# A sandwich layer of attention and FFN: residual sums, offsets, refinement and weight loads in other steps

## The diff under test

In batches 1 to 6 the last two residual sums on GpSimd go from step 26, ahead of the third `times_reciprocal`, to step 29, behind the third `normalise`; in the last batch from step 27 to step 30. Their rows are sent at step 31 instead of 27, in the last batch behind its last `contexts_together`. The next batch's input normalisation on ScalarE (`X_NORM_AT`, the pieces with the offsets) and its transposes (`XT_AT`) get other steps, and the first refinement of a batch goes from step 11 to 13 where it was not there already. In the last batch the FFN's rows and gate and up weights are loaded from step 12 on instead of 14, the down weights from step 21 instead of 23, and `denominators_even` stands behind the maxima's rows on the queue.

```diff
@@ -291,8 +291,8 @@
 
 
     MAXIMA = NH * T
-    XT_AT = (12, 14, 15, 16)
-    X_NORM_AT = (7, 9, 13, 14)
+    XT_AT = (11, 12, 14, 16)
+    X_NORM_AT = (8, 9, 13, 15)
     Y_STATS_AT = (8, 16, 18, 19)
     X_STATS_AT = (2, 3, 4, 5)
     OTOTAL = 12
@@ -421,6 +421,7 @@
     turns.close()
     ffn = ffn_tiles(nc, ctx, B, S, H, I)
     DOWN_PARTS = 4
+    LOAD_AT, DOWN_AT = 12, 21
 
     shared = Shared()
     shared.ffn, shared.minus_half = ffn, minus_half
@@ -550,7 +551,7 @@
                         if b * STEPS + n:
                             sp.wait_ge(st_full, GH * (b * STEPS + n))
                         fill(b + later, g)
-                if n % 8 == 5:
+                if n % 8 == 5 and not last:
                     denominators_even(b * O + n // 8)
                 if n % 8 == 1 and b * O + n // 8 and not (last and n > 1):
                     contexts_together(b * O + n // 8 - 1)
@@ -560,6 +561,8 @@
                         max_rows(b + later, g)
                 if n % 8 == 1 and last and n > 1:
                     contexts_together(b * O + n // 8 - 1)
+                if n % 8 == 5 and last:
+                    denominators_even(b * O + n // 8)
                 if n == 6 and b:
                     load_residual(b, 0)
                     load_residual(b, 1)
@@ -568,7 +571,7 @@
                     load_residual(b, 3)
                     send_rows(b, 0)
                     send_rows(b, 1)
-                if n == (30 if last else 27) and b:
+                if n == 31 and b and not last:
                     send_rows(b, 2)
                     send_rows(b, 3)
                 j = job_at(STORE_AT, b, n)
@@ -577,25 +580,26 @@
                     sp.dma_start(jobs[j][1], w_out).then_inc(quant_out, 16)
                     if j + 2 < len(jobs):
                         load_raw(j + 2)
-                if n == 14 and last:
+                if n == LOAD_AT and last:
 
                     sp.wait_ge(side_free, side_at[("k", KC - 1), b] + 1)
                     sp.wait_ge(rot_free, rot_at[("x", T - 1), b] + 1)
                     sp.wait_ge(rows_out, T * 16)
                     sp.dma_start(ffn.x_rows[:], middle[1].rearrange("(t p) h -> p t h", p=P)).then_inc(ffn.x_in, 16)
                     sp.wait_ge(quant_out, len(jobs) * 16)
-                if n == 18 and last:
+                if n == LOAD_AT + 4 and last:
                     gate_s, up_s, down_s = ffn_scales
                     sp.dma_start(ffn.gs_in[:], gate_s.rearrange("(f p) -> p f", p=P), allow_slow_non_contiguous=True).then_inc(ffn.s_in, 16)
                     sp.dma_start(ffn.us_in[:], up_s.rearrange("(f p) -> p f", p=P), allow_slow_non_contiguous=True).then_inc(ffn.s_in, 16)
                     sp.dma_start(ffn.ds_rows[:], down_s.partition_broadcast(P)).then_inc(ffn.s_in, 16)
-                if last and 15 <= n < 15 + 2 * KC:
-                    name, c = ("gate", "up")[(n - 15) // KC], (n - 15) % KC
-                    rows, dst = ((gate_d, ffn.gate_q), (up_d, ffn.up_q))[(n - 15) // KC]
+                if last and LOAD_AT < n <= LOAD_AT + 2 * KC:
+                    which, c = divmod(n - LOAD_AT - 1, KC)
+                    name = ("gate", "up")[which]
+                    rows, dst = ((gate_d, ffn.gate_q), (up_d, ffn.up_q))[which]
                     sp.dma_start(dst[:, c, :], rows[c * P:c * P + P, :]).then_inc(ffn.w_in[name], 16)
-                if last and 23 <= n < 23 + DOWN_PARTS:
+                if last and DOWN_AT <= n < DOWN_AT + DOWN_PARTS:
                     part = ffn.F // DOWN_PARTS
-                    blocks = slice((n - 23) * part, (n - 23) * part + part)
+                    blocks = slice((n - DOWN_AT) * part, (n - DOWN_AT) * part + part)
                     sp.dma_start(ffn.down_in[:, blocks, :], down_d.rearrange("(f p) h -> p f h", p=P)[:, blocks, :]).then_inc(ffn.w_in["down"], 16)
                 if n == 18 and b + 2 < B:
                     sp.wait_ge(rot_full, rot_at[("x", T - 1), b + 1] + 1)
@@ -605,6 +609,8 @@
             turn(b, False)
         turn(B - 1, True)
         contexts_together(B * O - 1)
+        send_rows(B - 1, 2)
+        send_rows(B - 1, 3)
         load_residual(B, 0)
         load_residual(B, 1)
 
@@ -747,7 +753,7 @@
                 if last and n == 27:
                     pool.wait_ge(ffn.ln_step["in"], AGGR)
                     pool.tensor_tensor(ffn.norms["in"]["rstd"][:], ffn.norms["in"]["varpe"][:], minus_half[:], ALU.pow).then_inc(ffn.ln_rstd["in"], 1)
-                if n == (27 if last else 26) and b:
+                if n == (30 if last else 29) and b:
                     add_residual(b, 2)
                     add_residual(b, 3)
                 if n == (28 if last else 26):
@@ -887,7 +893,7 @@
                     side_high(before[1], before[0], side_at[before])
                 inverted = {2: b * O - 1, 12 if last else 10: b * O, 20: b * O + 1, 28 if last else 26: b * O + 2}.get(n, -1)
                 turned = {2: b * O - 1, 12 if last else 10: b * O, 21: b * O + 1, 28 if last else 26: b * O + 2}.get(n, -1)
-                refined = {3: b * O - 1, 13 if last else 11: b * O, 22: b * O + 1, 29 if last else 27: b * O + 2}.get(n, -1)
+                refined = {3: b * O - 1, 13: b * O, 22: b * O + 1, 29 if last else 27: b * O + 2}.get(n, -1)
                 act.wait_ge(pv_done, PV0 + b * STEPS + n - 1)
                 for j in range(GH):
                     act.wait_ge(st_full, b * (GH * STEPS) + GH * n + j + 1)
```

## The program it belongs to

```python
def _L0_attn_ref(hidden_states, Wq, bq, Wk, bk, Wv, bv, Wo, bo):
    ...
    scale = 1.0 / jnp.sqrt(jnp.float32(HEAD_DIM))
    q = _split_heads(hidden_states @ Wq + bq)
    k = _split_heads(hidden_states @ Wk + bk)
    v = _split_heads(hidden_states @ Wv + bv)
    scores = jnp.einsum('bhqd,bhkd->bhqk', q, k) * scale
    probs = jax.nn.softmax(scores, axis=-1)
    ctx = jnp.einsum('bhqk,bhkd->bhqd', probs, v)
    b, h, s, d = ctx.shape
    ctx = ctx.transpose(0, 2, 1, 3).reshape(b, s, h * d)
    return ctx @ Wo + bo

def _L0_ffn_ref(x, gate_w, up_w, down_w, gate_scale, up_scale, down_scale):
    def _quantized_matmul(x, w, scale):
        wq = w.astype(jnp.float8_e4m3fn).astype(x.dtype)
        y = jnp.einsum('bsi,io->bso', x, wq)
        return y * scale
    gate = jax.nn.silu(_quantized_matmul(x, gate_w, gate_scale))
    up = _quantized_matmul(x, up_w, up_scale)
    fuse = gate * up
    return _quantized_matmul(fuse, down_w, down_scale)

# x: 8 x 512 x 512, 32 heads of 16, inner width 1536, all float32
x = x + _layernorm(_L0_attn_ref(_layernorm(x, axis=-1), Wq, bq, Wk, bk, Wv, bv, Wo, bo), axis=-1)
x = x + _layernorm(_L0_ffn_ref(_layernorm(x, axis=-1), gate_w, up_w, down_w, gate_s, up_s, down_s), axis=-1)
```

## The kernel as it stood

| | |
|---|---|
| time, median of three runs (lowest to highest) | 1581.19 us (1579.67 to 1581.88) |
| the profiled execution: its time, its span | 1580.35 us, 1578.3 us |
| TensorE busy in the span | 1487.7 us (94%) |
| VectorE, ScalarE, GpSimd busy | 1022.5 us (65%), 908.2 us (58%), 787.1 us (50%) |
| TensorE busy in four stretches of 114 us, 531 to 987 us | 110.36, 108.92, 107.65, 107.45 us |
| TensorE busy from 987 to 1025 us, in which the last batch nears its end | 26.82 of 38 us |
| TensorE busy from 1025 to 1300 us, in the FFN | 274.18 of 275 us |
| chain of work that ended last, by engine | PE 81%, DVE 5%, DMA 3%, POOL 3%, issue 2%, SPq 2%, ACT 2% |

### Its profile

One profiled execution on the slowest core, in us unless ns is written; L12 is line 12 of the kernel. 1 busy time (PEld: TensorE's weight loads), 2 busy tenths in 40 slices (PEclk: granted clock), 3 DMA queues, 4 the chain that ended last, 5 costly groups with the idle time before them and its releaser, 6 DMA issues.

```text
span 1578.3 us, 23406 instructions
## 1 busy us (share of the span) xinstructions
PE 1487.7 (94%) x8304; PEld 568.5 (36%) x8304; DVE 1022.5 (65%) x1817; ACT 908.2 (58%) x1642; POOL 787.1 (50%) x783
## 2 busy tenths in 40 slices
PE   5999999899899999899899899799999999999996
PEld 2222222222222222222222222145555555555553
DVE  5888878688788688688688678642524435345243
ACT  4587778678777777677777777732222222222221
POOL 3364755766676576566666652533323223232232
PEclk9999999999999999999999999999999999999998
DMA  6233233333333332233332323512010120101110
GB/s 166 69 83 81 51 95 83 90 86 87 88 83 88 85 89 84 83 82 88 91 81 63 91 56 104 164 47 94 27 54 27 58 77 27 54 27 61 47 54 27
DMA packets 95532, 118.00 MB, mean 75 GB/s; under 512 B 23988, under 2 KB 54708, under 8 KB 95412
## 3 DMA queue, kind: packets, MB, share of 16 engines
q1 hardware_dynamic: 95416, 116.51, 26.0%
HBM read 52.45 MB, written 21.50 MB: 47 GB/s over the span
## 4 chain that ended last, share of the span: by engine, by line
PE 81%; DVE 5%; DMA 3%; POOL 3%; issue 2%; SPq 2%; ACT 2%; DVEq 0%; POOLq 0%; ACTq 0%
PE ring L1579 21%; PE side L1150 18%; PE contexts L1234 13%; PE down_sums L1593 11%; PE scores L1218 9%; PE maxima_scores L1195 6%; DVE maxima L998 3%; DMA q_stack<-max_parts 1%; DMA x_residual<-in_L_attn_hidden_states 1%; PE maxima_scores L1203 1%; POOL y L701 1%; PE ring L1561 1%; ACT probs L894 1%; SPq L495 1%; PE down_sums L1150 1%
## 5 line engine op out<-in xcount | busy, mean ns | idle before, releaser
L998 DVE TENSOR_REDUCE maxima<-maxima_scores 128x1 f32<-128x512 f32 x1024 | 654.4, 682 | 162.6 <-PE maxima_scores L1195 158.2
L894 ACT ACTIVATE probs<-scores 128x512 f32<-128x512 f32 x1024 | 553.7, 598 | 162.8 <-PE scores L1218 158.4
L1218 PE MATMUL scores<-q_stack,k_stack 64*128 64x512 f16 x1024 | 317.3, 386 | 46.9 <-ACT probs L894 30.7
L1195 PE MATMUL maxima_scores<-k_stack,q_stack 64*128 64x512 f16 x1024 | 320.1, 387 | 5.2 <-DVE maxima L998 2.7
L1429 POOL TENSOR_TENSOR fuse_low<-fuse,fuse_high 128x512 fp32r<-128x512 f32 x96 | 137.7, 1434 | 358.5 <-ACT fuse_high L1457 358.5
L1234 PE MATMUL contexts<-probs,v_around_ones 128*32 128x512 f32 x2048 | 278.8, 617 | 4.4 <-ACT ctx_raw L834 1.7
L1519 DVE SCALAR_TENSOR_TENSOR fuse<-ring,up_scale,gate 128x512 f32<-128x512 f32 x96 | 72.1, 751 | 302.2 <-PE ring L1579 287.3
L1457 ACT CAST fuse_high<-fuse 128x512 fp32r<-128x512 f32 x96 | 59.4, 619 | 258.7 <-PE down_sums L1593 234.9
L1218 PEld LDWEIGHTS scores<-q_stack,k_stack 64*128 64x128 f16 x1024 | 61.4, 94 | 369.4 <-ACT probs L894 285.8
L1593 PE MATMUL down_sums<-down_q,fuse_high 128*128 128x512 f32 x380 | 164.7, 433 | 0.0
L1593 PE MATMUL down_sums<-down_q,fuse_low 128*128 128x512 f32 x380 | 148.9, 392 | 0.0
(11 more groups left out here) (228 smaller groups left out, 2148.6 us busy)
## 6 DMA issues: line engine op xcount, KB each, us to landing
q_stack<-qkT SPq DMA_DIRECT2D x192, 64.0 KB, 2.0
k_stack<-qkT SPq DMA_DIRECT2D x192, 64.0 KB, 2.0
x_rows<-in_L_attn_hidden_states SPq DMA_DIRECT2D x8, 1024.0 KB, 5.4
x_residual<-in_L_attn_hidden_states SPq DMA_DIRECT2D x32, 256.0 KB, 3.1
middle_rows<-y SPq DMA_DIRECT2D x32, 256.0 KB, 3.0
x_rows_ffn<-middle_rows SPq DMA_DIRECT2D x8, 1024.0 KB, 5.5
x_residual_ffn<-middle_rows SPq DMA_DIRECT2D x8, 1024.0 KB, 7.9
out_rows<-y_ffn SPq DMA_DIRECT2D x32, 256.0 KB, 2.2
```

The lines of the kernel that those rows point to most:

```text
L894: act.activation(probs[:, n % 2, j, :], work[(b * (GH * STEPS) + GH * n + j) % RING][:], ACT.Exp, scale=float(D) ** -0.5).then_inc(p_full, 1)
L998: dve.tensor_reduce(maxima[:, g % 2, at:at + 1], bank[:], AX.X, ALU.max).then_inc(rot_free, 1)
L1195: mm = pe.matmul(bank[:], q_st[half, s, qc * P:qc * P + P], k_st[half, s, :], start=True, stop=True)
L1218: mm = pe.matmul(work[i % RING][:], k_st[half, s, c * P:c * P + P], q_st[half, s, :], start=True, stop=True)
```

## Expected

TensorE was taken to set attention's time step by step, except where GpSimd holds it up once a batch. At most 7 x 5.6 = 39 us saved, less some 8, left about 30 us: 1551 us, range 1539 to 1570.

## Timing with the edit

Change in run time: -2.2%.

The changed kernel takes 1544.68 us (median of 4 runs, 1542.6 to 1546.25) against 1580.43 us before (4 runs, 1576.61 to 1581.88). The ratio is 0.9777, 95% interval 0.9755 to 0.9798: faster by 35.75 us.

The account below looks back on a forecast made before the run.

Parts of the forecast that it names:

- The event: Once a batch near step 27, late residual sums on GpSimd delay ScalarE and TensorE: 4.01 + 1.55 = 5.6 us.
- the multiplication can follow ScalarE's exponential at once: Third multiplication of denominators on GpSimd: with the sums at step 29 it no longer starts behind them; 5.6 us a batch.
- a place where the rows have landed: Step 29, behind the third contexts: by then the residual rows' transfer, for which GpSimd sat idle 10.65 us, is done.
- 27.5 us in seven waits: ScalarE's waits for the multiplication over attention, read as nearly 4 us each; six counted for batches 1 to 6.
- 39 us "at most": Upper limit of the saving over attention: seven events, six in batches 1 to 6 and one in the last, 7 x 5.6.
- one more event of 5.6 us: The last batch's wait, later than the stretch read, counted as about one more event like those of batches 1 to 6.
- the loads together with the first refinement: Earlier FFN loads and the moved first refinement: worth a microsecond or two at most.
- 8 us off: Deduction: TensorE may wait about 0.5 us twice in each of seven batches at transposes; ScalarE's own load takes some freed time.
- The way to a slower end: Late normalisation of step 13 and 15 stops TensorE: 7 x 2 x 4.55 = 64 us against 39 saved, about 1606; slower 0.06.

## Looking back

### Why the prediction was right, and where a step of it failed

The forecast was 1551 us with a range of 1539 to 1570 and a chance of 0.90 for faster; measured were 1544.68 us against 1580.43 us.

**The main cause.** In batches 1 to 6 the last two residual sums stood on GpSimd ahead of other work that TensorE needed soon, and they are now behind it. With only these sums moved to step 29 and their sends to step 31, everything else as before, the kernel took 1544.72 us. With the sends alone moved it took 1577.45 us, ratio 0.9992 with 1 inside its interval. The last quarter of a batch (eight steps, counted between two of ScalarE's copies of contexts), in which the sums stand, shrank from 33.91 to 28.13 us on average, 34.7 us in six batches.

**The event was read rightly.** The forecast said that GpSimd waits for residual rows, the multiplication of denominators waits for GpSimd, ScalarE's refinement for the multiplication, TensorE's scores for ScalarE, and that a slow step follows. It priced this at 4.01 us of standing and 1.55 us of slow step, 5.6 us a batch; 5.8 us came, with the second wait that is told next gone as well. The Trainium skill, "Perfetto Trace Analysis", section "Tensor Engine Instruction (MATMUL, LD_WEIGHTS)", says that GpSimd works strictly first in, first out. The trace before agrees: ScalarE's exponential ended at 769.02 us, and the multiplication that needed only that started at 774.24 us, behind sums for whose rows GpSimd had sat idle for 10.65 us.

**The step that failed: "the multiplication can follow ScalarE's exponential at once" as the whole reason for the gain.** It is one of two. With the multiplication ahead of the sums but the sums still in step 26, ScalarE's wait vanished and the kernel still took 1569.75 us, 9.6 us less instead of 35. Behind the sums also stood the parts of the projection, on which SyncE's queue waits; the maxima's rows for the next batch's first scores stand behind that on the queue. TensorE's wait for these rows grew from 15.5 to 33.2 us. In the last quarters of batches 1 to 6 there had been none, and now there was one of 2.49 to 3.69 us in each. The forecast had the sums at step 29 and took that only as a place where the rows have landed. With the sums one place earlier, behind the contexts but ahead of the key parts of the projection, the kernel took 1558.27 us, and those six waits were 1.86 to 2.09 us long; behind the key parts it took 1544.72 us and there was none. The wait for the multiplication was hiding the second one. In batch 5 the maxima's rows were issued 789.18 - 761.22 = 27.96 us into the last quarter before and 782.45 - 756.61 = 25.84 us with the multiplication freed, against 763.95 - 741.59 = 22.36 us with the whole change: before they were latest of all, but TensorE had lost so much time at ScalarE by then that it wanted them later too. The sum came out because step 29 lies behind both; that the place chosen for the rows' sake also cleared the key parts was luck as far as the forecast goes.

**Sizes that were off.** The forecast read ScalarE's 27.5 us in seven waits as nearly 4 us each; six of them, one in each of batches 1 to 6, are 4.02 to 4.76 us long and the seventh, in the last batch, 0.41 us. Its 39 us "at most" were passed: the last quarters of six batches gave 34.7 us and the last batch 8.9, 43.6 us together, of which some went again elsewhere. The last batch was counted as one more event of 5.6 us and gave 8.9 us in the traces. Its sums are 4.1 us of that (put back alone, the last batch took 106.50 us instead of 102.38). The remaining 4.7 us lie with the earlier loads, the order on the queue and the later sends; no run separates these, so their cause stays open. The forecast gave the loads together with the first refinement one or two microseconds. In four other traces of kernels whose last batch is as in the kernel before (111.23 us), it took 109.19 to 111.38 us, so part of the 4.7 us is spread. Some 2 us of the last batch's gain were lost again: the FFN's first product followed the last copy of contexts by 2.32 us after and by 0.18 us before, and the chain there runs through VectorE's copies of the down weights.

The forecast took 8 us off for new waits at the normalisation and transposes and for ScalarE's own load. The second quarters of the batches (the second eight steps of each) grew by 4.1 us in the traces, with TensorE's transposes waiting 4.1 us for ScalarE's normalisation in twelve waits of at most 0.3 us. The way to a slower end, 3 us twice in each of seven batches, did not occur.

### What to carry to other kernels

Work that nobody needs soon belongs in an engine's list behind all that others wait for, not only behind the item whose wait the chain shows: list what stands behind it and who waits for each. When one wait is taken away and little is gained, look in the new trace for the wait that grew; its cause may have been there before, under cover of the first. Waits that hide one another have no price of their own. In the order tried here, freeing the multiplication gave 9.6 us and the last place in the list, past the key parts, gave 13.6 us; in another order the shares may differ, which no run here shows.

### What the runs showed of the hardware

I had not expected how differently TensorE comes out of two stops that look alike. In both, TensorE waits for the row maxima of the next batch's first scores. The windows of the run with only the multiplication ahead of the sums: stretch, then busy time of each engine, the granted clock, the share of the DMA engines and GB/s.

```profile
772.00:780.00 8.00, 8.00 (x55) 1.98 (x49) 6.57 (x12) 5.96 (x13) 7.60 (x7) 1.00 0.16 38
780.00:784.00 4.00, 1.85 (x10) 0.51 (x6) 1.34 (x3) 1.14 (x3) 3.67 (x5) 1.00 0.27 60
784.00:786.00 2.00, 1.28 (x12) 0.27 (x12) 0.83 (x2) 0.80 (x2) 0.78 (x1) 0.92 0.28 68
786.00:788.00 2.00, 2.00 (x9) 0.26 (x6) 1.04 (x2) 0.90 (x3) 0.00 (x0) 0.50 0.41 98
788.00:790.00 2.00, 2.00 (x8) 0.67 (x8) 1.05 (x3) 1.07 (x3) 0.86 (x1) 0.72 0.27 66
```

TensorE's timeline there, 776 to 790 us:

```profile
784.72 0.39 PE L1221 MATMUL scores<-q_stack,k_stack 64*128 64x512 f16 x1 [2.87 <-DMA q_stack<-max_parts]
...
785.25 1.56 PE L1237 MATMUL contexts<-probs,v_around_ones 128*32 128x512 f32 x8
```

The same windows and timeline of the run with the sums one step earlier than in the change, at step 28, behind the contexts and ahead of the key parts:

```profile
770.00:773.00 3.00, 1.40 (x7) 0.44 (x6) 1.14 (x2) 0.91 (x2) 2.83 (x3) 1.00 0.17 36
...
774.00:776.00 2.00, 2.00 (x16) 0.43 (x9) 1.75 (x4) 1.61 (x4) 0.00 (x0) 1.00 0.58 175
```

```profile
773.26 0.39 PE L1221 MATMUL scores<-q_stack,k_stack 64*128 64x512 f16 x1 [1.86 <-DMA q_stack<-max_parts]
...
773.80 1.06 PE L1237 MATMUL contexts<-probs,v_around_ones 128*32 128x512 f32 x8
```

After a stop of 2.87 us for the maxima's rows the clock was granted at 0.50 (1.2 GHz) from 786 to 788 us, and the eight context products that started at 785.25 us took 1.56 us. After one of 1.86 us for the same rows it stayed at 1.00 (2.4 GHz), and they took 1.06 us. From the first score product behind the stop to the first of the next step, TensorE took 789.78 - 784.72 = 5.06 us in the first run and 776.74 - 773.26 = 3.48 us in the second, so the longer stop cost 1.58 us more than the difference in length. The Trainium skill, "TensorE: Matmul & The Clock Gate", section "Part 1: The HAM clock gate", lists two states of the clock, half rate and full, and puts the half rate after idling. The stretches at 0.50 and 1.00 agree; those between (0.92 and 0.72) I read as holding a change from one to the other.
